# Layer-1 attention: operand loads issued three steps ahead and behind the maxima, the first operands and the value table fetched during the projections, and the layer-0 output product run ahead

**Trace summary.** The page is one execution under the profiler, slowest core; times in us unless marked ns, Lnnn a source line. Parts: engine busy times, 40 slices in busy tenths (PEclk is TensorE's granted clock), DMA queues, the critical chain, the costliest instruction groups (busy, mean ns, idle before and its releaser), DMA issues. The chain is left out here.

```text
span 1776.6 us, 43130 instructions
## 1 busy us (share of the span) xinstructions
PE 1346.3 (76%) x16991; PEld 910.0 (51%) x16991; DVE 1076.4 (61%) x2159; ACT 865.0 (49%) x1824; POOL 457.8 (26%) x496
## 2 busy tenths in 40 slices
PE   5998699998999997675773207676586868879998
PEld 3554344444444443664543106455465646756765
DVE  6775699999999996443777404444343434334444
ACT  3665577777777776124674003333343423634443
POOL 5554411111111111110000101111111111547776
PEclk9999699999999999556886556888787877989999
DMA  4778233323333330112454322223222321142221
GB/s 108 186 190 193 55 69 78 69 60 73 69 81 68 64 67 15 36 42 74 167 214 151 95 95 79 82 70 83 79 80 85 80 83 35 45 127 71 73 66 38
DMA packets 109260, 155.18 MB, mean 87 GB/s; under 512 B 25515, under 2 KB 85752, under 8 KB 104329
## 3 DMA queue, kind: packets, MB, share of 16 engines
q1 hardware_dynamic: 101256, 139.82, 29.6%
q0 software_dynamic: 7808, 12.64, 2.4%
HBM read 87.29 MB, written 61.41 MB: 84 GB/s over the span
## 5 line engine op out<-in xcount | busy, mean ns | idle before, releaser
L717 ACT ACTIVATE BIG<-psST 128x512 f32<-128x512 f32 (+1 forms) x768 | 362.1, 523 | 140.0 <-PE psST L678 129.1
L739 DVE TENSOR_REDUCE NM<-psS 128x2 f32<-128x512 f32 (+3 forms) x512 | 392.5, 807 | 44.2 <-PE psS L660 37.6
L1452 DVE TENSOR_REDUCE NM<-psS 128x4 f32<-128x512 f32 x256 | 170.7, 687 | 324.9 <-PE psS L1316 323.7
L1400 ACT ACTIVATE HX<-psST 128x512 f32<-128x512 f32 x256 | 150.2, 602 | 396.1 <-PE psST L1333 396.0
L1333 PE MATMUL psST<-BIG 106*128 106x128 bf16 x832 | 92.0, 240 | 129.9 <-DMA BIG<-LOG 128.1
L691 PE MATMUL psO<-BIG 128*32 128x512 f32 (+3 forms) x2048 | 178.3, 443 | 0.0
L672 PE MATMUL psST<-BIG 50*128 50x512 bf16 (+3 forms) x1024 | 143.3, 302 | 45.8 <-ACT BIG L717 34.6
L651 PE MATMUL psS<-BIG 48*128 48x256 bf16 (+3 forms) x1024 | 149.8, 308 | 3.3 <-DVE NM L739 2.5
L1316 PE MATMUL psS<-BIG 104*128 104x128 bf16 x832 | 94.6, 246 | 55.6 <-DMA BIG<-r_parts 52.0
L607 POOL TENSOR_TENSOR BIG<-BIG 128x128 f32<-128x128 f32 x64 | 26.1, 408 | 424.1 <-DVE BIG L757 410.2
L1333 PEld LDWEIGHTS psST<-BIG 106*128 106x128 bf16 x832 | 63.7, 109 | 135.4 <-DMA BIG<-LOG 131.5
(11 more groups left out here) (181 smaller groups left out, 2720.5 us busy)
## 6 DMA issues: line engine op xcount, KB each, us to landing
BIG<-q_stack SPq DMA_DIRECT2D x64, 192.0 KB
r_parts<-r SPq DMA_DIRECT2D x24, 512.0 KB, 3.9
BIG<-r_parts SPq DMA_DIRECT2D x26, 384.0 KB
q_stack<-OT_all SPq DMA_DIRECT2D x32, 192.0 KB, 2.8
k_parts<-OT_all SPq DMA_DIRECT2D x32, 192.0 KB, 2.9
BIG<-k_parts SPq DMA_DIRECT2D x64, 96.0 KB
q_parts<-BIG SPq DMA_DIRECT2D x16, 384.0 KB, 2.5
k_parts<-BIG SPq DMA_DIRECT2D x16, 384.0 KB, 2.5
```

Of the source, the lines that this page charges most:

```text
L717: nc.scalar.activation(PR[:, v % PRING, ab, 0:w], psST[:, (2 * v + ab) % 3, 0:w], ACT.Exp)\
L739: ins = nc.vector.tensor_reduce(heads[:, :, 4 * hp + qb:4 * hp + qb + 1], psS[:, 2 * u % 4:2 * u % 4 + 2, c0:c0 + (qb + 1) * P], AX.X, ALU ...
L1400: nc.scalar.activation(PR1[:, v % PRING1, :], psST1[:, v % 2, :], ACT.Exp).then_inc(exp1_done, 1)
L1452: nc.vector.tensor_reduce(NM1[:, g % 2, h * NBT + ks[0]:h * NBT + ks[0] + 4], psS1[:, u % 2, :].rearrange("p (k s) -> p k s", k=4), AX.X, ...
```

**Old kernel.**

| | us |
|---|---|
| three runs | 1766.26, 1770.19, 1778.59 |
| their median | 1770.19 |
| the profiled execution | 1778.45 |
| its span, first to last instruction | 1776.6 |

**Computes.**

```python
xn = _layernorm(x)
x = x + _L0_attn_ref(xn, ...) + _L0_ffn_ref(xn, ...)   # causal, 16 heads of 8; gated recurrent cell
xn = _layernorm(x)
x = x + _L1_attn_ref(xn, ...) + _L1_ffn_ref(xn, ...)   # attention over the 16 batch rows; 8 experts

# _L1_attn_ref: query is xn of shape (T, B, E), attention runs along T
scores = einsum('nqd,nkd->nqk', q, k) + einsum('nqd,qkd->nqk', q, rel_k)
probs = softmax(scores, axis=-1)
attn = einsum('nqk,nkd->nqd', probs, v) + einsum('nqk,qkd->nqd', probs, rel_v)
```

**Modification.**

- Layer-0 attention: the inverse of the sums moves from VectorE (`reciprocal`, 64 times) to GpSimd (`pow` with the exponent -1, 64 times, just ahead of the multiplication that reads it).
- Output stage: `psB` gets four slots. Three output products stand first, and in the loop the product of row b+3 stands behind the transposes of row b and the logits of row b-1.
- Layer-1 projections: GpSimd clears `RV1` (now a tile of its own), makes the constant rows once, and fills one slot (`QS1_last`, `KS1_last`) with them. SP fetches the constants and, at the head of each of the four passes, a quarter of `RV1` (17 DMAs). At the head of the last pass it also issues the load of step 0, ahead of the q and k stores of that pass. Scratch tiles of this block move into `GUW` and `HX`.
- Layer-1 attention: the slots are numbered by `slot(j) = (j + 4) % 5`. The other four slots get their constant rows from VectorE (one), ScalarE (two) and GpSimd (one). SP issues the loads of steps 1 and 2, then for each j the maxima of j and the load of step j+3, whose wait is for the exponentials of step j-2. `GUW` comes in eight pieces, one behind each of the steps 8 to 15.

```diff
-                        pool.wait_ge(inverted, n * NG + (g + 1))
+                        pool.wait_ge(o_evac, n * NG + (g + 2))
+                        nc.gpsimd.tensor_tensor(RI[:, g % 2].unsqueeze(2), OB[:, g % 2, :, HD:HD + 1], minus.unsqueeze(2), ALU.pow)\
+                          .then_inc(inverted, 1)
+                        pool.wait_ge(inverted, n * NG + (g + 2))
...
-                        dve.wait_ge(o_evac, j + 2)
-                        nc.vector.reciprocal(RI[:, g % 2].unsqueeze(2), OB[:, g % 2, :, HD:HD + 1]).then_inc(inverted, 1)
...
-        psB = ps(pc, "psB", [P, 2, 4, D])
+        psB = ps(pc, "psB", [P, 4, 4, D])
...
-                output(0, 0)
+                for n in range(3):
+                    output(n)
...
-                    if b + 1 < B:
-                        output(b + 1, (b + 1) % 2)
...
+                    if b + 3 < B:
+                        output(b + 3)
...
+        def load_pair(sp, j, q_slot, k_slot):
+
+            st, pair, g = j // NPAIR, j % NPAIR, slot(j)
+
+            def stacked(stack, r0, r1):
+                return stack[r0 * HD:r1 * HD].rearrange("p h k s -> p (h k s)")
...
+            for t, r0, r1 in Q_RUNS:
+                sp.dma_start(stacked(q_slot, r0, r1), q[t:t + 1].to_broadcast([r1 - r0, HD, 2 * NBT * P]))\
+                  .then_inc(stack1_in[g], 16)
+            for r0, r1 in K_RUNS:
+                sp.dma_start(stacked(k_slot, r0, r1), k[0:r1 - r0]).then_inc(stack1_in[g], 16)
...
+                sp.wait_ge(d_vg, 1)
                 for st in range(NST):
+                    c0 = st % 2 * (HD + 1)
+                    sp.dma_start(RV1[GW * st:GW * st + HD + 1, :, c0:c0 + HD + 1],
+                                 a["ident"][0:HD + 1, 0:HD + 1].unsqueeze(1).to_broadcast([HD + 1, B, HD + 1])).then_inc(rv_in, 16)
+                    for t in range(B):
+                        sp.dma_start(RV1[GW * st + B:GW * st + 2 * B, t, c0:c0 + HD],
+                                     a["relv"][MAXREL - t:MAXREL - t + B, :]).then_inc(rv_in, 16)
+                    if st == NST - 1:
...
+                        load_pair(sp, 0, QS1_last, KS1_last)
...
+                sp.wait_ge(d_rows, 3)
+                load(1)
+                sp.wait_ge(k_rows, 1)
+                load(2)
                 for j in range(NG1):
-                    put_maxima(j, j % NSLOT)
-                    after = j + NSLOT - 1
-                    if after < NG1:
-                        sp.wait_ge(exp1_done, j * GU1 + 2)
-                        load(after // NPAIR, after % NPAIR, after % NSLOT)
+                    put_maxima(j, slot(j))
+                    if j + 3 < NG1:
+                        if j == 0:
+                            sp.wait_ge(k_rows, 2)
+                        elif j == 1:
+                            sp.wait_ge(d_vg, 3)
+                        else:
+                            sp.wait_ge(exp1_done, (j - 1) * GU1 + 2)
+                        load(j + 3)
+                    if 8 <= j < 8 + NE:
+                        sp.dma_start(GUW[:, j - 8, :], a["gate_up"][:, (j - 8) * 2 * FI:(j - 7) * 2 * FI]).then_inc(gw_in, 16)
```

More of the change, by code:

```diff
@@ new lines, in program, with slot, source @@
+        rows1 = sb(pd, "rows1", [P, 3, P])
+        rows1b = C2[:, 2 * P:3 * P].bitcast(BF16).rearrange("p (n x) -> p n x", n=2)
+        wout, bout_row = C2[:, 0:P], C2[:, P:2 * P]
+        RV1 = sb(pd, "RV1", [P, B, 2 * (HD + 1)])[:]
+        d_in, d_rows, k_rows = sem("d_in"), sem("d_rows"), sem("k_rows")
+        rv_in, d_vg = sem("rv_in"), sem("d_vg")
+        stack1_in = [sem(f"stack1_in{g}") for g in range(NSLOT)]
+        def slot(j):
+            return (j + NSLOT - 1) % NSLOT
+        def load_pair(sp, j, q_slot, k_slot):
+            st, pair, g = j // NPAIR, j % NPAIR, slot(j)
+            def stacked(stack, r0, r1):
+                return stack[r0 * HD:r1 * HD].rearrange("p h k s -> p (h k s)")
+            def source(parts):
+                return parts[bass.ds(st, 1), :, pair * GW1:(pair + 1) * GW1, :]\
+                    .rearrange("a t (d h) s -> (a t) d (h s)", d=HD)
+            q, k = source(q1_parts), source(k1_parts)
+            for t, r0, r1 in Q_RUNS:
[3 more added lines that the diff above has]
+                sp.dma_start(stacked(k_slot, r0, r1), k[0:r1 - r0]).then_inc(stack1_in[g], 16)
+            rows = r1_parts[bass.ds(st, 1)].rearrange("a t f (k g h) s -> g (a t f k) (h s)", g=NPAIR, h=2)
+            sp.dma_start(q_slot[NROW:NROW + 3 * B].rearrange("p h k s -> p (h k s)"), rows[pair])\
+              .then_inc(stack1_in[g], 16)
@@ new lines, in constant_rows, with rsb @@
+        def constant_rows(op, q_slot, k_slot):
+            for n, stack in enumerate((q_slot, k_slot)):
+                ins = op(stack.rearrange("p h k s -> p (h k) s"), rows1b[:, n:n + 1, :].to_broadcast([P, 2 * NBT, P]))
+            return ins
+        pr = ExitStack()
+        def rsb(shape):
+            n = int(np.prod(shape[1:]))
+            at, rsb.n = rsb.n, rsb.n + n
+            assert rsb.n <= NE * 2 * FI
+            v = GUW[:, :, :].rearrange("p e f -> p (e f)")[:, at:at + n]
+            return v if len(shape) == 2 else v.rearrange("p (a b) -> p a b", a=shape[1])
@@ L1303, in _ @@
             def _(pe):
-                pe.wait_ge(d_vg, 2)
                 pe.wait_ge(d_in, 48)
@@ L1309, in body @@
                     if has(0):
-                        g = u // GU1 % NSLOT
+                        g = slot(u // GU1)
                         h, ks = blocks1(u)
@@ L1392, in _ @@
                 act.sem_inc(exp1_done, 2)
+                act.wait_ge(d_rows, 1)
+                for g in (1, 2):
+                    constant_rows(nc.scalar.copy, QS1[g], KS1[g]).then_inc(k_rows, 1)
                 def body(u, has):
```

113 lines of the change are left out of this document (42 added, 71 removed).

**Outcome.** New time over old: 0.962, so faster.

The changed kernel takes 1702.56 us (median of four, 1698.14 to 1706.21), the kernel before 1768.22 beside it: a ratio of 0.962, 95% interval 0.957 to 0.967. Faster was forecast and the time lies in the range of 1610 to 1730, but of the 108 us that the sum promised some 65 came: the time is 40 us above the forecast's own 1663, and nearer to the times of two rivals, 1710 and 1717.

A forecast was written before the change was run, and what follows sets the result against it. Output stage and layer-1 attention were taken as bound by an order of waits or by transfers, the attention by narrow loads. Terms -31 + 27 - 1 - 103 = -108 against the profiled 1778.45 gave 1663 us, range 1610 to 1730.

The forecast's parts named there:

- 1710: Projections, rival: small packets hold the queue, so the refill waits 18.4 us in all four passes; 74 instead of 27; chance 0.07.
- Output stage: Output stage: one more row ahead has the product done before it is wanted, 4.1 us per row instead of 6.34; -31.
- Start of the attention: Layer-1 attention: first transposed scores near 35 us into the block instead of 93.6, about 59 of the 103 us gained.
- Steady steps: Layer-1 attention: with the queue kept full, thirty more loads take 402 us, within an attention term of -103.
- 13.4 us per load: Layer-1 attention: rate assumed for queued loads, between the start's 13.22 and 12.37 and the steady part's cap of 14.5.
- the steady steps stay: Layer-1 attention, rival: TensorE's 15.26 us at lower clock or late maxima keep steps; only the start is won; 1717 us; chance 0.17.
- maxima still alternating: Layer-1 attention, sign of being wrong: maxima that still alternate would show that the order was not it.
- A better order saves only its holes: Layer-1 attention, steady part: the load queue is nearly always full already, so reordering gains only its empty moments.
- full for nearly all of the steady part: Layer-1 attention before the change: the DMA queue of loads, at most 14.5 us per load, seldom runs empty.
- A load is narrow: Layer-1 attention: a load fills two DMA engines, not sixteen, by a busy share of 0.14; reordering does not spread it.
- Projections: Layer-1 projections: +9 for the table's DMAs in three passes, +18 for load 0 ahead of the q stores; +27 (0 to +45).
- Layer 0: Layer-0 attention: VectorE loses 14.8 us of reciprocals but has little slack; GpSimd's power takes 1.01 to 4.04 us; -1.

**Why the prediction was right, and where it was off.**

**Direction and range**: right. The three large terms came with their signs, the small one of layer 0 did not. The range held because it took in the rivals: the time is 40 us from the forecast's own. The sum of the profile is -80 where -108 stood; of the 28 us missing, 22 are the attention's, 7 the projections', 4 layer 0's, and the rest gave 4 back.

**Output stage**: -31 forecast, -31.8 measured, with a period of 3.87 instead of 4.1.

**Start of the attention**: first maxima 26 us in, some 25 forecast; first transposed scores 35.1 us in, near 35 forecast.

**Steady steps**: this term was mis-sized. Counted as the sum counts, load 1 is usable 22.8 us into the block (997.20), and thirty more with the pieces of `GUW` take 430. `GUW` cost 13.5 of them instead of 8, which leaves 13.9 per load instead of "13.4 us per load": 14.4 us, 5.5, and 1.4 until load 1. The error was to let the start's 12.4 and 13.2 weigh in the steady rate: the cap came from the steady part itself and was the better row. With `GUW`, 14.52 per step lies between the forecast's own 13.7 and the 15.2 of the rival "the steady steps stay". That rival's first reason, TensorE's pace at its lower clock, is not what held the mean: with wide loads the same steps took 12.8. Why a load in the middle takes about 1 us more than the start's mean of 12.8 stays open; the maxima's amount is not it.

That maxima would come 13 to 14 us apart "evenly" was wrong, and by the prediction's own sign, "maxima still alternating", the order was not it; yet the order did give something (next paragraph). TensorE waits some 5 us for a load and goes on at a lower clock, 17 us in all; the following load has then landed, or nearly, and the next step runs through at clock 1.00 in 10 or 11. The mean is the loads' rate, as the runs with wide loads and with `GUW` behind show. The alternation is mostly the wait, and for about a third TensorE's clock.

"A better order saves only its holes" agrees with the traces; that the queue was "full for nearly all of the steady part" does not quite. It stood empty for 39.5 of 432 us before and for 7.5 of 421 after, 1.1 us less per step. The steps fell by 0.8 us with `GUW` in them, and by 1.2 without (14.06 per step). With four loads ahead the holes came back, and the waits for maxima too. Some 40 us were given back there, about half of them in two steps that only that variant has, so the steady order is worth about 1 us per step.

"A load is narrow" was right, and more than a bound: with DMAs of 8 rows a load takes 7.4 to 7.9 us, and another 3.6 points go. Its "two engines, not sixteen" was read from one microsecond (0.14). While the first loads queue up the share is 0.49, about eight engines, and over the steps after it is 0.39.

**Projections**: +27 forecast, +33.8 measured, and the split was another one. The last pass with its end is 18.9 us longer: 14.1 by load 0 ahead of the stores, where 18 was forecast, and 4.8 that stay without it. That ScalarE's wait grew by just 18.4 was chance. The table was forecast at 3 us in each of three passes; the second and third are 4.7 and 5.5 longer, of which its other place gave 3.9 and 3.3 back. The first lost 4.6 by two causes, of which one, GpSimd's filling of a slot "beside this block's TensorE and VectorE work", had been put at nothing.

**Layer 0**: GpSimd's power of the last group, after:

```profile
706.81 2.91 POOL L605 TENSOR_TENSOR BIG<-BIG 128x16 f32<-128x16 f32 x1 [0.74 <-DVE BIG L738]
```

It takes 2.91 us on 128x16, between the bounds of 1.01 and 4.04. Inside the block it hides and VectorE's saved 14.8 us bring nothing; behind the last group nothing covers it, and it is paid once, +2.9. That end was not looked at.

**What to carry to other kernels.**

Ask of a transfer how many DMA engines it fills before asking in which order to issue it: the share of busy engines while such transfers queue up tells, over more than one microsecond, and cutting them otherwise can be worth as much as the order. Small, urgent transfers go ahead of bulk on a queue, and a bulk transfer that has to wait before it goes out leaves a hole and then stands close in front of the next urgent one; a prefetch moved into an earlier block goes last there, behind everything that block's end waits for. A rate for the steady state is read in the steady state.

**What was not expected of the hardware.**

GpSimd's copies of 128x4096 held up VectorE's subtractions of two tiles: three of them, 0.69 us each elsewhere, took 8.36 while GpSimd copied for 7.7. The first ended at 801.33, 0.54 us behind GpSimd's first copy (800.79), and the second at 805.33, 0.54 behind its second (804.79); with the copies moved away each took 0.69 again. The Trainium skill ("SBUF — State Buffer", "SBUF: two separate sides") says that an operation of VectorE with two inputs in SBUF and one of GpSimd that reads SBUF share a port and one blocks the other whole; the trace agrees.

SP issues six DMAs of 8 rows in 2.0 us, as long as three of 24, 16 and 8 rows (1.97): at the start thirteen a load cost it 4.3 us where seven cost 4.2.
